# A fused graph-transformer layer: new order of the weight steps, half as many whole steps, a shorter end

**Profile.** How to read it: one execution, slowest core, us unless ns; L and a number is a source line. 1 busy time by engine, 2 the same in 40 slices (tenths; PEclk the granted TensorE clock), 3 DMA queues, 4 the chain that set the end, 5 groups by cost and what they waited for, 6 DMA issues and landing times.

```text
span 190.1 us, 3035 instructions
## 1 busy us (share of the span) xinstructions
PE 180.6 (95%) x1057; PEld 160.6 (84%) x1057; DVE 159.2 (84%) x326; ACT 135.2 (71%) x241; POOL 14.6 (8%) x29
## 2 busy tenths in 40 slices
PE   4899999999999999999999999999999999999963
PEld 5757587878889889899897898889998999999741
DVE  1499979969877999999999999999999679988422
ACT  3061536799999964989999998896985497862420
POOL 3699000000000000000000000000000000000010
PEclk9999999999999999999999999999999999999997
DMA  6999999999889999999898878996889986900002
GB/s 192 369 421 357 386 406 400 340 391 335 254 257 311 301 406 414 351 353 367 320 346 328 296 278 268 393 292 219 333 292 409 332 300 234 394 3 0 0 0 83
DMA packets 18802, 55.75 MB, mean 293 GB/s; under 512 B 1450, under 2 KB 2218, under 8 KB 18788
## 3 DMA queue, kind: packets, MB, share of 16 engines
q1 hardware_dynamic: 18356, 55.34, 80.2%
q10 hardware_dynamic: 432, 0.23, 0.4%
HBM read 55.17 MB, written 0.39 MB: 292 GB/s over the span
## 4 chain that ended last, share of the span: by engine, by line
issue 85%; POOL 7%; DMA 3%; PE 2%; DVE 1%; ACT 0%; ACTq 0%; POOLq 0%
POOL scratch L302 6%; DMA ends<-in_dst_dram 3%; PE acc L798 1%; PE small L793 1%; POOLq L96 0%; POOL scratch L298 0%; DVE yt L605 0%; POOL rstd L300 0%; PE wk L621 0%; DVE hf L453 0%; ACT et L430 0%; ACTq L318 0%; ACTq L317 0%; ACT f_hid L433 0%; POOL endf L295 0%
## 5 line engine op out<-in xcount | busy, mean ns | idle before, releaser
L479 DVE TENSOR_TENSOR w_lo<-raw,w_hi 128x768 fp32r<-128x768 f32 x98 | 88.9, 952 | 4.9 <-ACT w_hi L315 4.8
L315 ACT CAST w_hi<-raw 128x768 fp32r<-128x768 f32 x98 | 78.7, 842 | 15.2 <-DMA raw<-in_w_dram 11.1
L684 PE MATMUL acc<-raw,xT 128*128 128x384 f32 x88 | 30.8, 487 | 0.2 <-ACT xT L325 0.2
L684 PE MATMUL acc<-w_hi,xT_hi 128*128 128x384 f32 x88 | 26.0, 376 | 0.0
L684 PE MATMUL acc<-w_hi,hid_hi 128*128 128x384 f32 x96 | 25.7, 349 | 0.0
L684 PE MATMUL acc<-w_hi,hid_lo 128*128 128x384 f32 x96 | 24.4, 335 | 0.0
L684 PE MATMUL acc<-w_lo,hid_hi 128*128 128x384 f32 x96 | 24.4, 335 | 0.0
L684 PEld LDWEIGHTS acc<-raw,xT 128*128 128x128 f32 x88 | 16.1, 191 | 8.4 <-ACT xT L325 0.4
L684 PE MATMUL acc<-w_hi,xT_lo 128*128 128x384 f32 x88 | 22.5, 335 | 0.0
L684 PE MATMUL acc<-w_lo,xT_hi 128*128 128x384 f32 x88 | 22.4, 336 | 0.0
L513 DVE CUSTOM_DVE_ANT_0 qk<-h,vecs 128x768 f32<-128x768 f32 x18 | 17.1, 952 | 0.8 <-ACT h L336 0.8
(11 more groups left out here) (103 smaller groups left out, 216.0 us busy)
## 6 DMA issues: line engine op xcount, KB each, us to landing
raw<-in_w_dram SPq DMA_DIRECT2D x31, 1152.0 KB, 7.2
vecs<-in_vectors_dram SPq DMA_DIRECT2D x9, 768.0 KB, 5.8
raw<-in_qkv_dram SPq DMA_DIRECT2D x6, 1152.0 KB, 7.6
raw<-in_proj_dram SPq DMA_DIRECT2D x2, 1152.0 KB, 6.0
raw<-in_w_dram SPq DMA_DIRECT2D x3, 384.0 KB, 4.6
out_dram<-yt SPq DMA_DIRECT2D x2, 192.0 KB, 1.9
x_sb<-in_x_dram ACTq DMA_DIRECT2D x1, 192.0 KB, 3.2
x_sb<-in_x_dram SPq DMA_DIRECT2D x1, 192.0 KB, 3.0
```

Of the source, the lines that this page charges most:

```text
L315: nc.scalar.copy(w_hi[:, n % PARTS, :], raw_of(s)).then_inc(hi_done, 1)
L479: nc.vector.tensor_tensor(w_lo[:, n % PARTS, :], raw_of(s), w_hi[:, n % PARTS, :].bitcast(F32), ALU.subtract).then_inc(lo_done, 1)
L684: last = nc.tensor.matmul(bank[:, a, 0:HALF], left, right[:, a * HALF:(a + 1) * HALF], start=opens and k == 0, stop=closes and k == len(pa ...
```

**Old kernel.**

| | before |
|---|---|
| time, median of 3 runs | 192.0 us (192.0 to 192.09) |
| profiled execution: its time | 191.82 us |
| profiled execution: its span | 190.1 us |
| PE busy | 180.6 us (95%) |
| DVE busy | 159.2 us (84%) |
| ACT busy | 135.2 us (71%) |
| POOL busy | 14.6 us (8%) |
| moved by DMA | 55.75 MB, 293 GB/s over the span |
| DVE, busy tenths in 40 slices of 4.75 us | 1499979969877999999999999999999679988422 |
| PE, the same | 4899999999999999999999999999999999999963 |
| granted TensorE clock, mean | 0.994 |

**Reference program.**

```python
xn = _layernorm(x, axis=-1)
x = x + _L0_gnn_ref(xn, ...) + _L0_mix_ref(xn[None], ...)[0]
x = x + _L0_ffn_ref(_layernorm(x, axis=-1)[None], ...)[0]

# gat_layer, for each head (edges src -> dst; layer 2 has one head)
h = (x @ W).reshape(n, H, C)
e = leaky_relu(alpha_s[src] + alpha_d[dst], 0.2)
e = exp(e - segment_max(e, dst)[dst])
out = segment_sum(h[src] * (e / (segment_sum(e, dst)[dst] + EPS)), dst) + b
# _L0_mix_ref, 12 heads of 64, 256 features
q_p, k_p = relu(ratio * q @ proj_mat.T) + 1e-3, relu(ratio * k @ proj_mat.T) + 1e-3
out = (q_p @ (k_p.T @ v)) / (q_p @ k_p.sum())     # then @ proj_w.T + proj_b
# _L0_ffn_ref
out = gelu(x @ in_weight.T + in_bias) @ out_weight
```

**Modification.** The steps come one to a transfer, with 12 buffers of one step in place of 4 of three. The q, k and v steps follow head 0 in place of head 2. Eleven steps are whole in place of 22: 0 to 4 and six later ones. All tables of places are new. All one-hot tiles are made on VectorE, eight chunks in one instruction (before: 16 chunks on GpSimd, 48 on VectorE, one each), before the first split. The first normalisation is done in three pieces, and GpSimd has only the constants and the two powers. A few small VectorE instructions of each head (diag, ntop, dene) are gone, as is one of the two ScalarE passes of the ELU. The feature tiles are made by a Relu of ScalarE from PSUM and an addition of VectorE in SBUF, in place of one VectorE pass from PSUM. At the end the raw residual is transposed, the mean is taken out through centred weights, the factor rstd is multiplied in behind the first feed-forward matmuls, the residual is added by TensorE, the last matmuls use two 64-row halves, and the output halves are stored from two queues; the 11 filler matmuls (WARM_END) are gone.

```diff
-STEPS_PER_LOAD = 3
-QKV_AFTER = 3
+STEPS_PER_LOAD = 1
+QKV_AFTER = 1
...
-RAW = 4
+RAW = 12
...
-WHOLE = (0, 1, 2, 3, 4, 7, 8, 9, 10, 12, 13, 15, 18, 22, 24, 28, 30, 36, 48, 58, 64, 65)
+WHOLE = (0, 1, 2, 3, 4, 36, 38, 47, 54, 60, 63)
...
-WARM_START, WARM_END = 13, 11
+WARM_START, WARM_END = 13, 0
...
-HEAD_AT = dict(zip(STAGES, (1, 2, 6, 6, 6, 7, 7, 8, 10, 9, 11, 12, 13, 14, 16, 19)))
-BESIDE_AT = dict(zip(STAGES, (1, 2, 5, 4, 5, 6, 6, 7, 9, 8, 10, 10, 13, 14, 16, 19)))
-TAIL_AT = dict(zip(STAGES, (0, 1, 2, 2, 3, 3, 6, 5, 6, 6)))
+HEAD_AT = dict(zip(STAGES, (1, 12, 16, 17, 17, 18, 18, 19, 21, 20, 22, 23, 24, 25, 27, 30)))
+BESIDE_AT = dict(zip(STAGES, (2, 3, 6, 6, 7, 8, 8, 9, 10, 10, 12, 12, 15, 16, 18, 19)))
+TAIL_AT = dict(zip(STAGES, (0, 1, 2, 1, 2, 2, 5, 3, 5, 5)))
...
-PAIR_STARTS = (41, 53, 65, 71, 78, 92)
-PAIR_AT = dict(zip("pair_features features pair_products keep_att pair_num divide".split(), (0, 0, 3, 2, 5, 5)))
-AO_TURN, AO_HI, AO_LO = (PAIR_STARTS[-1] + k for k in (6, 7, 6))
-SRC_BY_POOL, SRC_BEFORE_RSTD = 16, 1
-HOT_BEFORE_LO, HOT_BEFORE_SPLITS, HOT_REST_AT = 10, 19, 2
-COUNT_AT, COUNTED_AT = 10, 11
-SMALLS_AFTER, VECS_AFTER, FIRST_VECS_AFTER = 3, 4, 2
-ROW_SPLIT_AT = 8
+QK_TAKE, QK_TURN, QK_TURNED, V_TAKE = 0, 2, 2, 2
+PAIR_STARTS = (30, 37, 44, 50, 56, 62)
+PAIR_AT = dict(zip("pair_features clip features pair_products keep_att pair_num divide".split(), (0, 1, 1, 4, 4, 6, 7)))
+AO_TURN, AO_HI, AO_LO = (PAIR_STARTS[-1] + k for k in (11, 12, 12))
+FFN_LOADS_AT, CENTRE_AT = 86, 100
+HALF_ROWS = P // 2
+HOT_RUN, HOT_PAIR, SINGLE_LOADS = 8, 2, 0
+HOT_BEFORE_LO, HOT_BEHIND_LO = 8, 0
+PIECES = ((0, 1), (1, 3), (3, TB))
+COUNT_AT, COUNTED_AT, SCALED_AT = 4, 10, 21
+ROWS_AFTER, SMALLS_AFTER, VECS_AFTER, FIRST_VECS_AFTER = 9, 18, 13, 14
+ROW_SPLIT_AT, LOW_ROWS_AT = 3, 7
...
+                if u < 2:
+                    tile, where = end_arrays[u]
+                    sp.dma_start(tile, where).then_inc(edges_landed, 16)
...
-            pool.wait_ge(edges_landed, 32)
-            nc.gpsimd.tensor_copy(endf[:, :, :], ends[:, :, :]).then_inc(endf_ready, 1)
-            pool.wait_ge(endf_ready, 1)
-            for c in range(SRC_BEFORE_RSTD):
-                nc.gpsimd.tensor_scalar(hot[:, 0, c, :], column[:, :], endf[:, 0, c:c + 1], None, ALU.is_equal)
-            pool.wait_ge(var_ready, 1)
-            nc.gpsimd.tensor_tensor(rstd[:, :], vpe[:, :], minus_half[:, :], ALU.pow).then_inc(rstd_ready, 1)
-            for c in range(SRC_BEFORE_RSTD, SRC_BY_POOL):
-                last = nc.gpsimd.tensor_scalar(hot[:, 0, c, :], column[:, :], endf[:, 0, c:c + 1], None, ALU.is_equal)
-            last.then_inc(hot_src_ready, 1)
-            pool.wait_ge(var_ready, 2)
-            nc.gpsimd.tensor_tensor(rstd[:, :], vpe[:, :], minus_half[:, :], ALU.pow).then_inc(rstd_ready, 1)
+            nc.gpsimd.iota(column[:, :, :], [[1, P], [0, HOT_PAIR]], base=0, channel_multiplier=0,
+                           allow_small_or_imprecise_dtypes=True).then_inc(column_ready, 1)
+            for n in range(2):
+                pool.wait_ge(var_ready, n + 1)
+                nc.gpsimd.tensor_tensor(rstd[:, :], vpe[:, :], minus_half[:, :], ALU.pow).then_inc(rstd_ready, 1)
+                if n == 0:
+                    pool.wait_ge(qkT_psum, 2)
+                    nc.gpsimd.memset(w_cent[:, :, :], 0.0).then_inc(clear_parts, 1)
...
-            for a in range(2):
-                act.wait_ge(xT_psum, a + 1)
-                nc.scalar.copy(xT[:, 3 * a:3 * a + 3, :].rearrange("p t n -> p (t n)"), wk[:, a, 0:HALF]).then_inc(xT_f_ready, 1)
-            nc.scalar.copy(halves(xT_hi[:, :, :].rearrange("p t n -> p (t n)")), blocks(wk)).then_inc(xT_hi_ready, 1)
+            for k, (t0, t1) in enumerate(PIECES):
+                act.wait_ge(xT_psum, k + 1)
+                piece = small[:, 0:P] if k == 0 else wk[:, k - 1, 0:(t1 - t0) * P]
+                nc.scalar.copy(xT[:, t0:t1, :].rearrange("p t n -> p (t n)"), piece).then_inc(xT_f_ready, 1)
+            act.wait_ge(xT_f_ready, len(PIECES))
+            nc.scalar.copy(xT_hi[:, :, :], xT[:, :, :]).then_inc(xT_hi_ready, 1)
...
-                nc.scalar.activation(et[:, :], yt[:, :], ACT.Relu, scale=-1.0).then_inc(neg_ready, 1)
-                act.wait_ge(neg_ready, c + 1)
-                nc.scalar.activation(et[:, :], et[:, :], ACT.Exp, scale=-1.0).then_inc(elu_exp_ready, 1)
+                nc.scalar.activation(et[:, :], yt[:, :], ACT.Exp, bias=minus_one[:, 0:1], scale=1.0).then_inc(elu_exp_ready, 1)
...
+            def clip(t):
+                act.wait_ge(feat_psum, t + 1)
+                if t:
+                    act.wait_ge(pair_att_psum, t)
+                nc.scalar.activation(feats, wk[:, :, :], ACT.Relu, scale=1.0).then_inc(clip_done, 1)
...
+            act.wait_ge(f_pre_ready, 1)
+            nc.scalar.activation(f_hid[:, :], f_pre[:, :], ACT.Gelu, bias=b_in_sb[:, 0:1], scale=1.0).then_inc(gelu_ready, 1)
+            act.wait_ge(ffn2_psum, 1)
+            nc.scalar.copy(yt[:, 0:HALF], acc[1 - G_OUT % 2][:, 0, 0:HALF]).then_inc(low_half_ready, 1)
+            act.wait_ge(low_half_ready, 1)
+            act.dma_start(out[:, 0:HALF], yt[:, 0:HALF]).then_inc(stored, 16)
...
-            def hot_rows(first, end):
-
-                for n in range(first, end):
-                    a, c = (1, n) if n < EC else (0, SRC_BY_POOL + n - EC)
-                    last = nc.vector.tensor_scalar(hot[:, a, c, :], column[:, :], endf[:, a, c:c + 1], None, ALU.is_equal)
-                last.then_inc(hot_dst_ready, 1)
-
+            def hot_run(n):
+                a, r = n // (EC // HOT_RUN), n % (EC // HOT_RUN)
+                pairs = HOT_RUN // HOT_PAIR
+                like = [P, pairs, P, HOT_PAIR]
+                ends_of_run = endf[:, a, r * HOT_RUN:(r + 1) * HOT_RUN].rearrange("p (u c) -> p u c", c=HOT_PAIR)
+                nc.vector.tensor_tensor(hot[:, a, r * pairs:(r + 1) * pairs, :, :], column[:, :, :].unsqueeze(1).broadcast_to(like),
+                                        ends_of_run.unsqueeze(2).broadcast_to(like), ALU.is_equal).then_inc(hot_ready, 1)
...
+            norm(x_sb, xn, 1, xn_ready, PIECES)
+            dve.wait_ge(edges_landed, 32)
+            nc.vector.tensor_copy(endf[:, :, :], ends[:, :, :]).then_inc(endf_ready, 1)
             dve.wait_ge(endf_ready, 1)
-            dve.wait_ge(const_ready, 4)
-            hot_rows(0, HOT_BEFORE_LO)
+            dve.wait_ge(column_ready, 1)
+            for n in range(HOT_BEFORE_LO):
+                hot_run(n)
             dve.wait_ge(xT_hi_ready, 1)
-            nc.vector.tensor_tensor(halves(xT_lo[:, :, :].rearrange("p t n -> p (t n)")), blocks(wk),
-                                    halves(xT_hi[:, :, :].rearrange("p t n -> p (t n)").bitcast(F32)),
-                                    ALU.subtract).then_inc(xT_lo_ready, 1)
+            nc.vector.tensor_tensor(xT_lo[:, :, :], xT[:, :, :], xT_hi[:, :, :].bitcast(F32), ALU.subtract).then_inc(xT_lo_ready, 1)
...
-                nc.vector.tensor_scalar(diag[:, :], ident[:, :], alpha[:, 0:1], None, ALU.mult).then_inc(diag_ready, 1)
+                dot(0).then_inc(source_ready, 1)
+                dve.wait_ge(source_ready, c + 1)
...
-                link(nc.vector.tensor_tensor_reduce(out=masked[:, :], in0=leaky[:, :], in1=absent[:, :], scale=1.0,
-                                                    scalar=-3e38, op0=ALU.add, op1=ALU.max, accum_out=top[:, :]))
-                nc.vector.tensor_scalar(ntop[:, :], top[:, :], -1.0, None, ALU.mult).then_inc(top_ready, 1)
+                nc.vector.tensor_tensor_reduce(out=masked[:, :], in0=leaky[:, :], in1=absent[:, :], scale=-1.0,
+                                               scalar=3e38, op0=ALU.add, op1=ALU.min,
+                                               accum_out=ntop[:, :]).then_inc(top_ready, 1)
...
-                                                    scalar=0.0, op0=ALU.mult, op1=ALU.add, accum_out=den[:, :]))
-                link(nc.vector.tensor_scalar(dene[:, :], den[:, :], DENOM_EPS, None, ALU.add))
-                nc.vector.reciprocal(rden[:, :], dene[:, :]).then_inc(rden_ready, 1)
+                                                    scalar=DENOM_EPS, op0=ALU.mult, op1=ALU.add, accum_out=den[:, :]))
+                nc.vector.reciprocal(rden[:, :], den[:, :]).then_inc(rden_ready, 1)
...
-                dve.wait_ge(feat_psum, t + 1)
-                if t:
-                    dve.wait_ge(num_psum, t)
-                nc.vector.tensor_scalar(feats, wk[:, :, :], FEATURE_EPS, FEATURE_EPS, ALU.add, ALU.max).then_inc(feat_ready, 1)
+                dve.wait_ge(clip_done, t + 1)
+                nc.vector.tensor_scalar(feats, feats, FEATURE_EPS, None, ALU.add).then_inc(feat_ready, 1)
...
-                link(nc.vector.tensor_tensor(x_sb[:, cols], acc[G_OUT % 2][:, a, 0:HALF], x_sb[:, cols], ALU.add))
-            for a in range(2):
```

(88 more changed lines are left out.)

189 lines of the change are left out of this document (102 added, 87 removed).

**After the run.** New time over old: 0.9707, so faster.

The kernel after takes 186.16 us (median of 4 runs, 185.85 to 187.32) against 192.0 us (also 4 runs, 191.93 to 192.09). The ratio is 0.9707, with a 95% interval of 0.9664 to 0.9749. The profiled execution took 185.85 us, its span is 183.9 us (190.1 us before). It was the fastest of the four, so the spans show a gain of 6.2 us where the medians show 5.8 us.

The account below looks back on a forecast made before the run. The prediction took TensorE to bound the kernel. Gains of 3.3 (steps), 2.3 (start), 3.5 (end) and 0.7 us (softmax) make 9.8 us; with 2 us of waits, 192.0 - 9.8 + 2 = 184.2 us; it predicted 184.0 us, range 181 to 188 us.

Parts of the forecast that it names:

- TensorE bounds the kernel: Whole kernel: TensorE is busy nine tenths or more of nearly every slice, so time moves with its work and both ends.
- the transfers have room: Whole kernel: the transfers, like ScalarE at 71% busy, were claimed to have room; no time was put on them.
- The start gives 2.3 us: Start: with GpSimd free of edge work, the first step starts at about 7.5 us instead of 9.78 us, 2.3 us sooner.
- Eleven steps from whole to split save 3.3 us: TensorE's steps: a whole step takes 1.34 us, a split one 1.04 us; eleven turned to split save 3.3 us.
- The end gives 3.5 us: End: hf scaling (0.87 us) and rstd (0.69 us) leave the path, 2 us of TensorE work runs beside statistics: 3.5 us.
- the softmax of layer 2 another 0.7 us: Layer 2: its shorter softmax gives perhaps 0.7 us more.
- VectorE costs 2 us of waits: Steps 24 to 65: VectorE's added subtractions make TensorE wait, put at 2 us of loss.
- My count of 77 us of VectorE's work against 72 us of TensorE's: Steps 24 to 65: about 77 us of VectorE work against 72 us of TensorE work, lead at most five steps.
- The strongest way to a slower kernel: VectorE can't keep up: one-hot runs delay the first split 4 us, late w_lo adds 8 us; about 194 us; slower 0.05.

Follow-up runs that it names:

- run 111: Not a label of a run: the words say that the same kind of record starts 111 ns apart later in a run.

**Why the prediction was right, and where it was off.**

The forecast was 184.0 us, with a range of 181 to 188 us and 0.93 for faster; the measured time is 186.16 us. The direction is right, the time lies in the range, and the gain was 5.8 us where 8.0 us were forecast. That the sum came so near is in part luck: one cost was left out and another was too high, and the start gave its share by a mechanism that the forecast didn't have.

The main cause of the measured 5.8 us is the sum of three gains on TensorE's path. In the profiled executions the span is 6.21 us shorter: 2.93 us at the end, 2.37 us in the start and the first 45 us, and 1.49 us of TensorE's work, less 0.58 us of later waits. (This execution was the fastest of its four, hence 6.21 and not 5.8 us.)

**TensorE bounds the kernel.** The forecast took this from the first step on. It holds from 45 us on and fails before. (Lag below is time by which TensorE is behind its own work, counted from its first step. The work is the sum of the distances at which its matmuls start when nothing holds them up. Att is a head's matrix of attention weights, which ScalarE scales and TensorE then transposes; I call that a turn of att.) In the kernel before the digit 9 of TensorE in the early slices (busy nine tenths or more) hid that it lived on the buffered steps while ScalarE waited 12.1 us for weights. With only the power for rstd moved ahead of GpSimd's edge work, the kernel before took 191.9 us against 192.0 us, and its profiled span stayed at 190.1 us, though its first step started 1.23 us earlier: casts and att stood at the same times from 34 us on. The forecast said that the transfers have room. Over the whole span they do (293 GB/s), from 8 to 30 us they don't. These are windows of the kernel before (length, then busy time of PE, PEld, DVE, ACT and POOL, then the granted clock, DMA share and GB/s):

```profile
8.00:20.00 12.00, 11.16 (x43) 7.56 (x44) 11.75 (x52) 4.74 (x8) 11.15 (x16) 1.00 1.03 385
20.00:30.00 10.00, 10.00 (x65) 7.36 (x64) 8.31 (x24) 3.49 (x6) 0.00 (x0) 1.00 1.03 404
```

The kernel after loads the DMA engines just as fully there (401 and 377 GB/s at a share of 1.03). Its transfers are not faster; what differs is what stands behind them in ScalarE's program and how finely they land. The waits of ScalarE of the kernel before from 8 to 45 us:

```profile
ACT w_hi L315 <- DMA raw<-in_w_dram: 11.1, 4, 4.2
...
ACT w_hi L315 <- DMA raw<-in_qkv_dram: 1.0, 1, 1.0
```

**The start gives 2.3 us.** The size came out (2.37 us for the start and the lag until 45 us together), but by another mechanism, so the agreement is luck. The first step moved by 1.66 us and not by 2.3 us, and a start 1.23 us earlier alone gave nothing, as just said. The gain became real because weights land one step at a time and, as I read it, because steps of q, k and v follow head 0, where nothing hangs on scores. The first was tested, the second is what remains. With three steps to a transfer (and the edge lists ahead of the large transfers) the kernel after took 187.68 us, 1.5 us more; start and lag together were 9.91 us against 8.41 us. The other 0.9 us of the 2.37 us is left to the order, the places and the start, and no run parts them. With the first step of the kernel after put off by 1.04 us the span grew by 1.0 us, so in the new kernel the start does count.

**Eleven steps from whole to split save 3.3 us.** The mechanism is right, the term too large: I had divided 6.72 us by five steps, with the tail of the last record in it. Records start 322.5 ns apart, a whole step is 4 x 322.5 = 1,290 ns and a split one 6 x 173.3 = 1,040 ns, so eleven save 2.75 us. The kernel after with 22 whole steps had 2.75 us more of TensorE's work and took 188.12 us, 2.0 us more by the medians and 2.6 us by the profiled spans.

**Missed: the new end costs TensorE time elsewhere.** The centring of the feed-forward weights needs six f32 matmuls with ones between the steps, 12 records, 1.25 us of work, which the forecast left out. With the old end put back the work fell by 1.26 us. The two terms give the measured change of work: -2.75 + 1.25 = -1.5 us.

**The end gives 3.5 us, the softmax of layer 2 another 0.7 us.** The forecast hid 2 us of transposes and first feed-forward matmuls beside the statistics. The end gave 2.93 us. The product of the feed-forward sums with rstd needs both branches. It starts at 178.78 us and waits for ScalarE's copy of the feed-forward sums (178.48 to 178.75 us): the matmuls (176.78 us, 1.67 us) last longer than the statistics and the power beside them, so not all of the 2 us that I had put on this was hidden. The other branch, rstd spread over a row by TensorE behind those matmuls, is done at 178.67 us, 0.1 us ahead. With the old end in the new kernel the stretch from the last aggregation on took 12.44 us against 10.00 us, so the new end gives 2.4 to 2.9 us gross, and net of its sums 1.2 to 1.7 us. Of the 0.7 us of the softmax at most 0.5 us came: right ahead of the last aggregation TensorE lost 0.51 us to ScalarE before and loses nothing after. This is inside the later lag, where other waits outweighed it.

**VectorE costs 2 us of waits.** The forecast put them between steps 24 and 65. They did not come. The lag after 45 us grew by 0.58 us to 3.13 us, and its largest pieces are two turns of att, at 114 and 124 us (1.0 and 0.7 us by the distances of starts), where TensorE waits for ScalarE. The timeline of the kernel after:

```profile
112.79 0.16 DVE L573 RECIPROCAL columns<-columns 128x1 f32<-128x1 f32 x1
...
112.95 0.90 ACT L326 CAST w_hi<-raw 128x768 fp32r<-128x768 f32 x1
...
113.69 0.99 ACT L386 ACTIVATE et<-yt,columns 128x768 f32<-128x768 f32 x1
...
114.53 0.44 ACT L363 ACTIVATE att<-score,columns 128x128 f32<-128x128 f32 x1
...
115.03 0.33 PE L761 MATMUL plane<-ident,att 128*128 128x128 f32 x1 [0.82 <-ACT att L363]
```

The factor is ready at 112.95 us; att is scaled only at 114.53 us, behind a cast and a pass of the ELU that stand ahead of it in ScalarE's program, and TensorE goes idle for 0.82 us. VectorE had done its part 1.6 us before, so here the order in ScalarE's program costs the time and not VectorE's load. The kernel before had the same kind of wait at 120 us, of 0.30 us. Taking eleven passes each off VectorE and ScalarE between steps 8 and 57 left the later lag at 3.16 us; those steps end by 97 us, so this shows that VectorE's load cost nothing up to there, and doesn't bear on the two turns. My count of 77 us of VectorE's work against 72 us of TensorE's was no reason for waits, as work of one head could be done beside the steps of the next. Still there is little room: with the feature tiles made by one VectorE pass from PSUM, the lag after 45 us doubled to 6.0 us and the kernel took 189.3 us. The forecast priced the feature addition at 0.6 us; it took 0.69 us. It left out that ScalarE's Relu gives back the PSUM banks which the next aggregation writes: with the single VectorE pass 2.6 of the added 2.9 us of lag stood at those aggregations. How much of it is the later release and how much VectorE's 3.2 us of extra work isn't parted.

The Trainium skill, page "VectorE: DVE Perf Modes", section "What auto-detection actually checks", says that a single source and the destination in SBUF, with outermost dimensions that are even or equal, let the engine run at double rate. The trace agrees as far as it goes: 1,024 f32 elements a partition took 691 ns from SBUF and 1,224 ns from PSUM, a ratio of 1.8.

Added up by the spans, 7.8 us were forecast and 6.21 us came. The steps gave 0.55 us less than I had put on them, the end 0.6 us less, and the sums for the centred weights cost 1.25 us that I had not seen. Against that the waits and the softmax together cost 0.58 us where the forecast had 2 - 0.7 = 1.3 us. The strongest way to a slower kernel, 12 us of waits for VectorE, did not set in. VectorE's one-hot tiles took 4.9 us and were done at 12.4 us, 4 us ahead of the first split step, and no late w_lo held TensorE up after step 24.

**What to carry to other kernels.**

- A busy digit of 9 on the bounding engine doesn't show that its start counts. Move the start alone in thought, and ask which instruction behind it waits for something that doesn't move: here a transfer, seen as ScalarE waiting 12.1 us for weights ahead of work that TensorE needs. The sum of such waits isn't the price: with 22 whole steps ScalarE waited 8.1 us in the first 45 us of the new kernel, and TensorE fell behind by 0.3 us only.
- Price a step by the distance of starts and not by a group's length divided by its count, and look for work that a shorter end puts in the middle: 1.25 us of sums took back over two fifths of the 2.93 us.
- When a shared PSUM bank passes between engines, ask which queue frees it, and not only what the pass costs. The same feature tiles made by VectorE alone made the kernel 3.1 us slower, nearly all of it in waits of TensorE for those banks; whether the late release or VectorE's extra work did it wasn't parted.

**What the runs showed of the hardware.**

The last feed-forward matmuls in two 64-row halves took 0.92 us for four records, the 48-row ones of the kernel before, one behind the other, 1.55 us. The records of the two halves start 6 to 7 ns apart in pairs, those of the 48-row matmuls 320 to 430 ns. The Trainium skill, page "TensorE: Matmul & The Clock Gate", section "Part 3: Packing small matmuls", says that matmuls in different row groups run at the same time; the trace agrees.

The kernel after ends without the 11 filler matmuls. Windows of its end, in the same form as those above:

```profile
172.00:176.00 4.00, 3.90 (x20) 2.81 (x19) 1.40 (x4) 2.17 (x5) 0.00 (x0) 1.00 0.00 0
176.00:178.00 2.00, 2.00 (x15) 1.52 (x14) 1.26 (x4) 0.95 (x2) 0.55 (x1) 1.00 0.00 0
178.00:180.00 2.00, 1.76 (x12) 1.00 (x11) 0.29 (x1) 0.67 (x2) 0.00 (x1) 1.00 0.00 0
```

TensorE goes from one short piece of work to the next there, and the granted clock reads 1.00, the level of 2.4 GHz, as it did with the fillers in the kernel before until 187 us: leaving them out cost no clock.

The 13 filler matmuls at the start were the other surprise. Their 26 records started 213 ns apart behind the first, and the same kind of record later in a run 111 ns apart. In the kernel after all fillers ran at 213 ns, they held TensorE until 7.29 us, and the first transpose, whose input was ready at 6.64 us, had to wait 0.65 us. In the six other runs of the new kernel the distance fell after 13 to 21 records, and where the power for rstd was not put off the first step started at 7.51 to 7.99 us in place of 8.12 us.

The views print a granted clock of 1.00 for this whole stretch, but the record behind them is empty at first. The first record of the granted clock in the trace of the kernel after starts at 7.64 us, and the distance falls between 7.50 and 7.68 us. In the eight other traces, with first records at 4.55 to 7.07 us, it also starts within the very interval in which the distance falls. So the 1.00 ahead of it is no measurement. That these fillers ran at the lower level, 1.2 GHz, is what the ratio of 213 to 111 ns suggests; no record says it outright.

An earlier start than 8.12 us was worth little. Of the runs with single transfers two began at 7.54 and 7.74 us and had lost more than that by 45 us (start and lag together 9.25 and 8.80 us against 8.41 us); one that began at 7.99 us kept it (8.26 us).
